# A graph layer on one core: adj in panels of 512 columns, read once, with h summed by row tiles of 32 rows

### What is the reference?

```python
ln(v) = (v - mean(v)) / sqrt(var(v) + 1e-5)              # over the 64 columns
ego = maximum(ln(x), 0)
u = par_u[0] * par_u[1] * (diag_u[:, None] * ego[:2048] @ W_u) + ego[:2048]
i = par_i[0] * par_i[1] * (diag_i[:, None] * ego[2048:] @ W_i) + ego[2048:]
e = concatenate([u, i])
h = adj @ (adj.T @ e)                                    # t = adj.T @ e, then h = adj @ t
out = x + ln(h) * gamma + beta + ego
```

### What was edited?

- Panels are 512 columns wide, so there are 10 of them. Every element of `adj` is read once.
- Groups 0 to 7 (4096 rows) land in two sets of 4 groups (4 MB each, 5 sets in a ring). After t is summed from them VectorE turns them in place, in 32x32 blocks and without a move between partitions. A 32-row stripe of partitions then holds its own quarter of the rows of h, with columns of all four segments of the panel. `sum_main` multiplies each stripe by itself: 128 matmuls a panel, each of 32 contraction rows x 64 output rows x 512 columns, in eight positions (four stripes, two halves), each stripe into a bank of its own. It needs t four times, shifted by 0 to 3 stripes: ScalarE writes the first, VectorE copies the others (`repeat_t`, 10 copies).
- Groups 8 and 9 ("rest") are moved by 32-partition blocks, 8 on ScalarE and 8 on GpSimd a panel, turned by VectorE, and summed with all 128 contraction rows (`sum_rest`).
- TensorE sums t two panels ahead of h. The loads into a set's slot wait for `t_turned`, which comes behind `sum_main` of the panel that held it.
- t is turned by a matmul with a folded identity, and the layer norm at the end uses all eight banks.

Of the diff, the new lines; the lines taken out stand in the kernel above.

```diff
+    W = 512
+    PANELS = N // W
+    SEG = W // NQ
+    SUB = SEG // Q
+    SET_GROUPS = 4
+    SET = SET_GROUPS * RB
+    SETS = 5
+    REST = (2 * SET_GROUPS, 2 * SET_GROUPS + 1)
+    REST_RB = len(REST) * RB
...
+        def set_slot(p, j):
+            return (2 * p + j) % SETS
+        def set_rows(p, j):
+            return sets[:, set_slot(p, j), :].rearrange("p (s c) -> p s c", s=SET)
+            if g in REST:
+                k = REST.index(g)
+                return rest[:, k * RB:(k + 1) * RB, :]
+            k = g % SET_GROUPS
+            return set_rows(p, g // SET_GROUPS)[:, k * RB:(k + 1) * RB, :]
+        def landed(p, g):
+            if g in REST:
+                return rest_in[REST.index(g)]
+            return set_in[set_slot(p, g // SET_GROUPS) * SET_GROUPS + g % SET_GROUPS]
+        def landings(p, g):
+            return 16 * (p + 1 if g in REST else (2 * p + g // SET_GROUPS) // SETS + 1)
...
+        def move_blocks(s):
+            dst = rest_kept[:, :].rearrange("p (g a r c) -> p g a r c", g=len(REST), a=NQ, r=RB)
+            src = rest[:, :, :].rearrange("p (g r) c -> p g r c", r=RB)
+            for a in range(NQ):
+                b = shifted(a, s)
+                yield (dst[b * Q:(b + 1) * Q, :, a, :, :], src[a * Q:(a + 1) * Q, :, :, b * SEG:(b + 1) * SEG])
+        def shifted(a, s):
+            return (a + s) % NQ
...
+                src = adj[g * ROWS:(g + 1) * ROWS, p * W:(p + 1) * W]
+                sp.dma_start(nat_rows(p, g), src.rearrange("(p r) c -> p r c", p=P)).then_inc(landed(p, g), 16)
+            for s, Wm in enumerate((W_u, W_i)):
+                    sp.dma_start(w_blk[half * D:(half + 1) * D, s, half * D:(half + 1) * D], Wm[:, :]).then_inc(w_in, 16)
+                for j in range(2):
+                    n = 2 * p + j
+                    if n == set_slot(2, 0):
+                        sp.wait_ge(e_ready, PAIRS)
+                    if n >= SETS:
+                        sp.wait_ge(t_turned, (n - SETS) // 2 + 2)
+                    for k in range(SET_GROUPS):
+                        natural(p, j * SET_GROUPS + k)
+                if p:
+                    sp.wait_ge(t_summed, t_count(p - 1, REST[-1]))
+                    sp.wait_ge(moved_act, p)
+                    sp.wait_ge(moved_pool, POOL_STEPS * p)
+                for g in REST:
+                    natural(p, g)
...
+            pool.wait_ge(ident_ready, 1)
+            pool.tensor_tensor(fold[:, :], ident[:, 0:D], ident[:, D:P], ALU.add).then_inc(fold_ready, 1)
...
+            moved = 0
+            for p in range(PANELS):
+                for g in REST:
+                    pool.wait_ge(landed(p, g), landings(p, g))
+                if p:
+                    pool.wait_ge(rest_summed, p)
+                for s in POOL_MOVES:
+                    if p == 0 and s == POOL_MOVES[0]:
+                        pool.wait_ge(res_ready, PAIRS)
+                    else:
+                        pool.wait_ge(moved_pool, moved)
+                    for dst, src in move_blocks(s):
+                        pool.tensor_copy(dst, src).then_inc(moved_pool, 1)
+                    moved += NQ
+            pool.wait_ge(moved_pool, moved)
+            pool.wait_ge(t_turned, LAST)
...
+            def move(p):
+                for g in REST:
+                    act.wait_ge(landed(p, g), landings(p, g))
+                if p:
+                    act.wait_ge(rest_summed, p)
+                for s in ACT_MOVES:
+                    for dst, src in move_blocks(s):
+                        last = nc.scalar.activation(dst, src, ACT.Copy)
+                last.then_inc(moved_act, 1)
+                act.wait_ge(t_summed, t_count(p, GROUPS - 1))
+                if p:
+                    act.wait_ge(t_turned, p)
+                nc.scalar.activation(tT_sb[:, :].rearrange("d (b q c) -> d b q c", b=SUB, c=Q),
+                                     tT_ps[p % 2][:, :].rearrange("d (q b c) -> d b q c", b=SUB, c=Q), ACT.Copy).then_inc(tT_ready, 1)
...
+                take_tT(p)
...
+                    take_quads(0)
+                move(p)
+                if p:
+                    take_quads(p)
+            act.wait_ge(main_summed, 1)
+            for a in range(2):
+                nc.scalar.activation(hT_main[:, :, a, :], h_ps[a][:, :].rearrange("d (s i) -> d s i", i=Q),
+                                     ACT.Copy).then_inc(hT_act, 1)
+            act.wait_ge(rest_summed, PANELS)
+            nc.scalar.activation(hT_last.rearrange("d (r q i) -> d r q i", q=NQ, r=RB),
+                                 h_ps[PAIRS - 1][:, :].rearrange("d (q r i) -> d r q i", q=NQ, r=RB),
+                                 ACT.Copy).then_inc(hT_rest, 1)
+            def out_squares(k):
+                act.wait_ge(h_turned, 2 * k + 1)
+                if k >= 2:
+                    act.wait_ge(out_summed, k - 1)
+                nc.scalar.activation(work(2 + k % 2), centred_ps(k)[:, :], ACT.Square).then_inc(out_squared, 1)
+            def out_root(k):
+                act.wait_ge(out_summed, k + 1)
...
+            def turn(p, g):
+                dve.wait_ge(t_summed, t_count(p, g))
+                tile = nat_rows(p, g).rearrange("p r c -> p (r c)")
+                nc.vector.transpose(tile, tile).then_inc(turned, 1)
+            def turn_rest(p):
+                dve.wait_ge(moved_act, p + 1)
+                dve.wait_ge(moved_pool, POOL_STEPS * (p + 1))
+                for half in range(2):
+                    part = rest_kept[:, half * RB * W:(half + 1) * RB * W]
+                    last = nc.vector.transpose(part, part)
+                last.then_inc(rest_turned, 1)
+            def repeat_t(p):
+                dve.wait_ge(quads_ready, p + 1)
+                for a, to in ((0, 2), (2, 0)):
+                    last = nc.vector.tensor_copy(t_rep[to * Q:(to + 2) * Q, 2, :], t_rep[a * Q:(a + 2) * Q, 0, :])
+                last.then_inc(reps_ready, 1)
+                for s in SHIFTS[2:]:
+                    for a in range(NQ):
+                        q = shifted(a, s)
+                        last = nc.vector.tensor_copy(t_rep[a * Q:(a + 1) * Q, s, :], t_rep[q * Q:(q + 1) * Q, 0, :])
+                    last.then_inc(reps_ready, 1)
...
+            def out_sum(k):
+                dve.wait_ge(out_squared, k + 1)
+                nc.vector.reduce_sum(stats[:, k, 2, :], rows64(work(2 + k % 2)), axis=AX.X).then_inc(out_summed, 1)
+            def out_scale(k):
+                dve.wait_ge(out_rooted, k + 1)
+                dve.wait_ge(h_turned, 2 * k + 2)
+                nc.vector.tensor_tensor(rows64(work(k % 2)), rows64(scaled_ps(k)[:, :]), per_row(stats[:, k, 4, :]),
+                                        ALU.mult).then_inc(out_scaled, 1)
+            out_sum(0)
+            for k in range(1, PAIRS):
+                out_sum(k)
+                out_scale(k - 1)
+            out_scale(PAIRS - 1)
...
+                if p == 0 and g % 2 == 0:
+                    pe.wait_ge(e_ready, g // 2 + 1)
+                if p >= 2 and g == 0:
+                    pe.wait_ge(tT_ready, p - 1)
+                pe.wait_ge(landed(p, g), landings(p, g))
+                    half = r % 2
+                    last = nc.tensor.matmul(tT_ps[p % 2][half * D:(half + 1) * D, :], e_sb[:, g * RB + r, :],
+                                            nat_rows(p, g)[:, r, :],
+                                            start=(g == 0 and r < 2), stop=(g == GROUPS - 1 and r >= RB - 2))
+                last.then_inc(t_summed, 1)
+            def turn_t(p):
+                pe.wait_ge(tT_ready, p + 1)
+                if p:
+                    pe.wait_ge(quads_ready, p)
+                for b in range(SUB):
+                    last = nc.tensor.matmul(tq_ps[:, b * D:(b + 1) * D], tT_sb[:, b * P:(b + 1) * P], fold[:, :],
+                                            start=True, stop=True)
+                last.then_inc(t_turned, 1)
+            def sum_rest(p):
+                pe.wait_ge(quads_ready, p + 1)
+                pe.wait_ge(rest_turned, p + 1)
+                for b in range(SUB):
...
+                        tile = rest_kept[:, half * RB * W:(half + 1) * RB * W].rearrange("p (m c) -> p m c", c=SEG)
+                        last = nc.tensor.matmul(h_ps[PAIRS - 1][half * D:(half + 1) * D, :],
+                                                t_rep[:, 0, b * D:(b + 1) * D], tile[:, :, b * Q:(b + 1) * Q],
+                                                start=(p == 0 and b == 0), stop=True, skip_group_check=True)
+                        if p == LAST and b == 0 and half == 1:
+                            last.then_inc(main_summed, 1)
+                last.then_inc(rest_summed, 1)
+            def sum_main(p):
+                pe.wait_ge(turned, 2 * SET_GROUPS * (p + 1))
+                for n, s in enumerate(SHIFTS):
+                    if n == 0:
+                        pe.wait_ge(quads_ready, p + 1)
...
```

(185 more changed lines are left out.)

347 lines of the change are left out of this document (24 added, 323 removed).

### What did one profiled run look like?

The page is one execution under the profiler, slowest core; times in us unless marked ns, Lnnn a source line. Parts: engine busy times, 40 slices in busy tenths (PEclk is TensorE's granted clock), DMA queues, the critical chain, the costliest instruction groups (busy, mean ns, idle before and its releaser), DMA issues.

```text
span 483.4 us, 5124 instructions
## 1 busy us (share of the span) xinstructions
PE 411.6 (85%) x1948; PEld 156.9 (32%) x1948; DVE 391.4 (81%) x378; ACT 338.9 (70%) x426; POOL 28.7 (6%) x30
## 2 busy tenths in 40 slices
PE   0768929456999989999996999998799999697995
PEld 0423304312333324333332333233333333242332
DVE  4665999939899959989993998899299999849912
ACT  3447992394899379799573979938397993848433
POOL 1121700000000000000000000000000000001062
PEclk9989978696999999999998999999799999979999
DMA  7999657374988999999999899999999999969311
GB/s 240 405 408 406 226 195 230 128 316 119 318 298 308 394 306 384 319 316 362 406 351 276 342 269 289 373 406 330 258 353 298 311 405 403 304 134 183 56 59 50
DMA packets 63112, 139.42 MB, mean 288 GB/s; under 512 B 4208, under 2 KB 37488, under 8 KB 63088
## 3 DMA queue, kind: packets, MB, share of 16 engines
q1 hardware_dynamic: 45360, 123.28, 74.0%
q10 hardware_dynamic: 17728, 15.82, 12.5%
HBM read 137.78 MB, written 1.31 MB: 288 GB/s over the span
## 4 chain that ended last, share of the span: by engine, by line
PE 47%; DMA 26%; DVE 10%; ACT 8%; issue 6%; SPq 2%; ACTq 0%; DVEq 0%
PE h_ps L773 29%; DMA landing<-in_adj_dram 26%; PE tT_ps L715 14%; ACT kept L397 6%; DVE kept L569 4%; DVE kept L575 3%; PE tT_ps L723 1%; PE tr_ps L750 1%; PE tr_ps L705 1%; DVE tT_sb L590 1%; SPq L254 1%; SPq L276 1%; SPq L292 0%; PE h_ps L693 0%; ACTq L260 0%
## 5 line engine op out<-in xcount | busy, mean ns | idle before, releaser
L397 ACT ACTIVATE kept<-landing 32x1024 f32<-32x1024 f32 x257 | 271.2, 1055 | 21.9 <-PE h_ps L773 15.9
L715 PE MATMUL tT_ps<-landing,e_sb 128*64 128x512 f32 x768 | 182.9, 627 | 15.6 <-DMA landing<-in_adj_dram 15.6
L569 DVE COPY kept<-landing 32x1024 f32<-32x1024 f32 x207 | 147.0, 710 | 13.4 <-ACT kept L397 7.9
L773 PE MATMUL h_ps<-kept,t_quads 128*64 128x512 f32 x480 | 144.5, 606 | 0.0
L575 DVE STREAM_TRANSPOSE kept<-kept 128x2048 f32<-128x2048 f32 x60 | 134.0, 2280 | 3.2 <-ACT kept L397 2.8
L773 PE MATMUL h_ps<-landing,t_quads 128*64 128x512 f32 x240 | 108.4, 604 | 9.8 <-issue 9.8
L715 PEld LDWEIGHTS tT_ps<-landing,e_sb 128*64 128x64 f32 x768 | 56.3, 144 | 129.6 <-issue 106.9
L575 DVE STREAM_TRANSPOSE landing<-landing 128x2048 f32<-128x2048 f32 x30 | 67.4, 2288 | 4.8 <-DMA landing<-in_adj_dram 4.6
L773 PEld LDWEIGHTS h_ps<-kept,t_quads 128*64 128x64 f32 x480 | 45.2, 140 | 43.6 <-issue 43.1
L773 PEld LDWEIGHTS h_ps<-landing,t_quads 128*64 128x64 f32 x240 | 33.1, 139 | 56.4 <-issue 56.2
L407 ACT ACTIVATE kept<-tr_ps 128x512 f32<-128x512 f32 x40 | 21.9, 595 | 35.7 <-PE tr_ps L705 35.5
(11 more groups left out here) (61 smaller groups left out, 151.0 us busy)
## 6 DMA issues: line engine op xcount, KB each, us to landing
landing<-in_adj_dram SPq DMA_DIRECT2D x48, 2048.0 KB, 13.0
landing<-in_adj_dram SPq DMA_DIRECT2D x30, 512.0 KB, 12.1
landing<-in_adj_dram ACTq DMA_DIRECT2D x30, 512.0 KB, 13.1
kept<-in_adj_dram SPq DMA_DIRECT2D x2, 2048.0 KB, 24.8
x_sb<-in_x_dram SPq DMA_DIRECT2D x5, 256.0 KB, 8.1
out_dram<-x_sb SPq DMA_DIRECT2D x10, 128.0 KB, 1.8
kept<-in_L_gnn_W_u_dram SPq DMA_DIRECT2D x2, 16.0 KB, 4.6
kept<-in_L_gnn_W_i_dram SPq DMA_DIRECT2D x2, 16.0 KB, 3.9
```

Source lines behind the costliest of these rows:

```text
L397: last = nc.scalar.activation(dst, src, ACT.Copy)
L569: last = nc.vector.tensor_copy(dst, src)
L715: last = nc.tensor.matmul(tT_ps[half * D:(half + 1) * D, :], e_sb[:, g * RB + r, :], nat_rows(p, g)[:, r, half * BANK:(half + 1) * BANK], ...
L773: last = nc.tensor.matmul(h_ps[k][half * D:(half + 1) * D, :], t[:, b, :], tile, start=(p == 0 and b == 0), stop=True, skip_group_check=True)
```

### How long did it take before?

| what | value |
|---|---|
| time, median of 3 runs | 482.26 us (481.45 to 484.45) |
| the profiled execution | span 483.4 us |
| TensorE matmul (PE) busy | 411.6 us (85%) |
| TensorE weight load (PEld) busy | 156.9 us (32%), 1948 loads |
| VectorE (DVE) busy | 391.4 us (81%) |
| ScalarE (ACT) busy | 338.9 us (70%) |
| GpSimd (POOL) busy | 28.7 us (6%) |
| DMA | 139.42 MB, mean 288 GB/s |
| chain that ended last, by engine | PE 47%, DMA 26%, DVE 10%, ACT 8%, issue 6% |
| idle before t's matmuls (L715) | 15.6 us, all for DMA of adj |

### Faster or slower?

Faster: a run takes 8.3% less time than it did.

The kernel after takes 444.06 us (median of 4 runs, 440.84 to 444.11) against 482.47 us for the kernel before (4 runs); the ratio is 0.917, with an interval of 0.912 to 0.923. It is faster by 38 us. The profiled execution of after took 440.84 us, with a span of 439.0 us. It was the fastest of the four; the others took 444.0 to 444.1 us.

The account below looks back on a forecast made before the run. The prediction took TensorE, with waits for adj, to bound the kernel before. First h near 80 us, 363 us for eight 41 us panels and two h of 17.4 us, and a norm of about 22 us gave 465 us, range 440 to 515.

Parts of the forecast that it names:

- TensorE bound: Kernel before, where the change acts: TensorE bounds it, with waits for adj between bursts; one 1024-column panel took 81.7 us.
- TensorE's turning: TensorE's turning of adj in the kernel before: the change takes it away; no separate size given.
- The small matmuls: Sums of h after the change: eight small positions overlap as two halves do, so h takes 17.4 us a panel.
- The rival: Sums of h: 256 weight loads a panel at 73 ns, 18.8 us against 13.9, add 49 us, giving 514 us.
- the terms of the sum: Whole kernel after: first h near 80 us, panels and last h 363 us, closing norm about 22 us.
- the closing norm: End of the kernel after: the norm starts after all sums and takes about 22 us.
- First h "near 80 us": Start of the kernel after: the first h starts near 80 us, with two panels of t done.
- GpSimd's copies of 32 x 1024: GpSimd in each panel: 8 copies need about 28 us, at 1.74 us for 512 elements; fits with little room.
- A period of "41 us": Each 512-column panel on TensorE: t 18.3 us, h 17.4, waiting for loads 4, turning t 1; eight such panels.
- the turning of t: TensorE in each panel of the kernel after: estimated at 1 us.
- the wait for loads: Behind each sum_main, where the next set's loads start: TensorE waits an estimated 4 us a panel.
- the two last h: After the eight panels: two more h of 17.4 us each.

### Why was the prediction right in its direction and too small?

The forecast was 465 us, 17 us faster; the kernel takes 444.06 us against 482.47, 38 us faster.

**The main cause of the outcome.** The kernel before paid twice for getting adj turned: it moved six groups in ten between partitions on ScalarE and VectorE, and read three groups again, 31 MB in all. The kernel after reads nothing again and moves only two groups in ten, because it turns the other eight where they lie. In the kernel before, cutting the second reads alone gave 463.8 us instead of 483.8, cutting most moves alone 461.5, and cutting both 423.0 instead of 483.3. So the two hide each other: 20 and 22 us apart, 60 together. With the moves, the first h starts at 95 us instead of 73, and the second bank of h waits 9.8 us for VectorE, which turns its group only behind the moves of two others and itself waits 7.9 us for ScalarE's moves. With the second reads, the loads of the next panel come late, because the DMA engines are full. The kernel after gets 38 of these 60 us. Here the bytes cost time only where the engines are full: with 25 MB of second reads put back into the kernel after, where the DMA engines had been busy for 0.72 of the time, it took 445.0 us. Copies cost far more there: with 210 copies of 32 x 1024 put back on VectorE, the kernel after took 517.5 us, with VectorE busy for 472 us.

VectorE in the kernel before, where the second bank of h waits (start, length, instruction, idle before and its releaser):

```profile
104.19 4.19 DVE L569 COPY kept<-landing 32x1024 f32<-32x1024 f32 x6 [7.90 <-ACT kept L397]
108.41 4.50 DVE L575 STREAM_TRANSPOSE landing<-landing 128x2048 f32<-128x2048 f32 x2
```

A part of the 60 us is the clock. The same 1948 instructions kept TensorE busy for 411.6 us in the kernel before (mean granted clock 0.947) and for 394.4 us with both cut (0.994), so about 17 us are the same work at a lower clock. No run separates them from the waits.

**TensorE bound.** The prediction said that TensorE bounds the kernel before, with waits for adj, and took TensorE's turning into its account. That holds only in part. With the turning of adj left out, the kernel before did not get faster but took 488.4 us. Its start was bound by the movers, and the prediction did not price this stretch. Behind 185 us the DMA engines were full, and TensorE was not. The windows of the kernel before (busy us of PE, PEld, DVE, ACT, POOL, then clock, DMA share, GB/s):

```profile
50.00:95.00 45.00, 28.23 (x138) 13.09 (x136) 44.36 (x41) 28.67 (x33) 8.55 (x5) 0.80 0.54 188
185.00:267.00 82.00, 77.00 (x374) 27.72 (x373) 71.38 (x64) 62.80 (x67) 0.00 (x0) 0.98 1.03 343
267.00:351.00 84.00, 77.90 (x368) 27.42 (x366) 70.79 (x64) 62.22 (x65) 0.00 (x0) 0.96 1.02 325
```

VectorE was busy 44.4 of the 45 us from 50 to 95 us, and TensorE 28.2. Whether TensorE's turning costs time once the moves and the second reads are gone was not tried: with both cut TensorE was busy 74.5 of 75 us a panel, with the transposes among them.

**The small matmuls.** That eight small positions overlap as two halves do was right: 128 matmuls of 32 rows took 13.92 us, as 32 full ones did. The rival, that 256 weight loads a panel at 73 ns each would hold them back and give 514 us, did not occur: the loads took 56.9 us in ten panels, 22 ns each, and ran beside the matmuls. The Trainium skill, "TensorE: Matmul & The Clock Gate", "The mechanism", says that weight loads overlap with running matmuls where the row groups differ; this trace agrees, with 5.7 us of loads beside 13.9 us of matmuls a panel. It does not show that the row groups have to differ, as the loads of all 128 rows for t ran beside t's matmuls too.

**The step that failed: the terms of the sum.** The overlap of the small matmuls, on which the forecast rested, came as forecast, but three terms of the sum that gave 465 us were too long. For the first h and for the closing norm the prediction gave no row.

- First h "near 80 us": it started at 69.5. VectorE began to turn the first panel at 40.3 us, with no moves ahead of it, and the last loads of the second panel, landed at 67.5 us, set the start. GpSimd's copies of 32 x 1024 took 1.03 us each; the prediction had priced them by an addition with two inputs at 1.74 us for 512 elements, which gave 28 us a panel where 8.3 were needed. That price was wrong too, but it was no term of the sum.
- A period of "41 us": the eight periods were 39.7 us on average, 317.4 us instead of 328. The matmuls of t (18.3 us), h (17.35) and the turning of t (1.0) were as forecast; the wait for loads, estimated at 4 us, was 2.8 us in the first period (0.52 + 0.77 + 0.78 + 0.77) and 3.1 us on average, since each group is summed as it lands. The rest is rounding: 18.3, 17.4, 4 and 1 make 40.7.
- The end: from the last sum of h at 423.4 us to the end of the span it took 15.6 us, not 22.

These give 10.5, 10.6 and 6.4 us; the two last h with the turn between them took 1.7 us more than the 34.8 put down. That is the way from 465 to the profiled span of 439.0 us, which belongs to a run of 440.84 us. Against the median of 444.06 us the sum was 21 us too long; for the other three runs, with a granted clock of 0.985 to 0.991 instead of 0.998, there is no trace that would tell which term was longer.

**What after still pays.** From the first h on, its four double periods take 317 us where the kernel before with both cuts takes 302, although TensorE has slightly less work in them (293 us busy against 298). TensorE stands idle for 24 us of them, against 3.5, and over the whole kernel its matmuls wait 28.6 us for adj, where the kernel before with both cuts waits for none. The loads of 6 MB start when the products of a panel are over, and land at 387 GB/s while TensorE sums t faster. That this wait would go with an earlier start of these loads is argued and was not tried.

### What carries over to other kernels?

Take two suspected costs away together as well as one at a time: where each hides behind the other, the single cuts add up to far less than the pair (42 us against 60 here). Look at how full the DMA engines are, and when, before counting bytes: 29 MB read again where the engines were full cost 20 us, and 25 MB read again where they were idle for a quarter of the time cost nothing that could be measured. Price the start of a pipeline for the kernel before as carefully as for the one after; 25 of the 44 us between the two profiled spans lay ahead of the first h.

### What did the runs show of the hardware?

**Copies of VectorE and GpSimd hold each other up.** In the kernel after with 210 copies put back on VectorE, such a copy of 32 x 1024 took 0.68 us as a rule. The timeline of VectorE and GpSimd, where GpSimd copies too:

```profile
180.15 10.45 POOL L287 COPY rest_kept<-rest 32x1024 f32<-32x1024 f32 x8 [35.78 <-PE h_ps L577]
180.19 4.42 DVE L457 COPY sets<-sets 32x1024 f32<-32x1024 f32 x3
184.65 2.31 DVE L454 STREAM_TRANSPOSE sets<-sets 128x2048 f32<-128x2048 f32 x1
187.00 4.15 DVE L457 COPY sets<-sets 32x1024 f32<-32x1024 f32 x3
```

VectorE's copies take 1.4 us each there, twice their time, and GpSimd's eight take 10.45 us where they take 8.7 in the kernel after. The transposes stay at 2.31 us, as long as without GpSimd. The Trainium skill, "SBUF — State Buffer", "SBUF: two separate sides", says that VectorE in a two-port mode and GpSimd take one pair of ports in turn and for a whole instruction. The copies agree in that both engines are held up, but one copy of each (0.68 and 1.03 us) would then take 1.71 us, and VectorE's three came in 4.42 us, 1.47 us each, so the turns do not last for the whole recorded time. Which mode the copies ran in the trace does not show. The transposes show that not every operation of VectorE takes part. In the kernel after GpSimd copies beside VectorE's transposes in the first panel:

```profile
40.26 17.66 DVE L454 STREAM_TRANSPOSE sets<-sets 128x2048 f32<-128x2048 f32 x8
49.68 8.68 POOL L287 COPY rest_kept<-rest 32x1024 f32<-32x1024 f32 x8 [0.17 <-POOL x_sb L271]
```

GpSimd's eight copies take 8.68 us there, and 8.68 us as well in the panels in which VectorE stands idle beside them (at 112.6 us, for one), and the transposes beside them take 2.27 us each. So that pair does not hold each other up.

**Less work for TensorE, and a slower clock.** With TensorE's transposes of adj left out (488.4 us), the kernel before showed a granted clock of 0.74 instead of 0.80 between 50 us and the first h, and 0.88 instead of 0.93 in the gap behind it. The sixteen matmuls of one bank of h took 9.68 us behind that gap, and 7.09 us where the clock was full. A share between one half and 1 is a mix of the levels of 1.2 and 2.4 GHz. Ahead of it TensorE had idled 5.85 us for adj and then 1.5 and 0.8 us for t. The kernel before shows both levels behind its own wait of 9.83 us, with a granted clock of 0.50 until 117.3 us and 1.00 from 118.1 us:

```profile
113.01 1.09 PE L773 MATMUL h_ps<-landing,t_quads 128*64 128x512 f32 x1 [9.83 <-issue]
113.89 1.06 PE L773 MATMUL h_ps<-landing,t_quads 128*64 128x512 f32 x1
...
118.09 0.59 PE L773 MATMUL h_ps<-landing,t_quads 128*64 128x512 f32 x1
```

In the profiled execution of the kernel after, where no idle of TensorE behind the start is over 2 us, the mean clock was 0.998, against 0.947 before.
